# The adapters' stage of a two-layer kernel, taken out of its own stage and spread over the two attentions beside it

## The edit

The stage of its own is gone. For batches 0 to 2 its TensorE work is cut into rounds ("xa" transposes, "lo" router, "hd" down product, "wt" transposes of the weights, "wb" their spread over rows, "up" up product, "xb" transposes for the second attention), each run as the side round of one step of the first attention, from step 80 to step 124. The VectorE operations behind a round run where a side round's result is taken; the layer norms and the choice of the experts (the same operations, on four tiles at a time instead of sixteen, in six parts) stand behind `invert` in steps 75 to 124. ScalarE takes the square roots and gelus between its exponentials. For batch 3 all of this, with Wo of batch 3, stands in units -2 to 8 of the second attention. The first projections of the second attention are issued while the first one still finishes its last product, its weights are loaded from unit 28 on, and the zeros of its value tiles are written earlier. In every unit of the second attention the query projection now stands behind the fourth scores and the key projection behind the fifth; ScalarE splits both after all five exponentials. Its buffers were moved to other places: the bank of queries is 7, results go to banks 4 and 6, and the probabilities have the other half of pT.

```diff
+ADAPTER_STEPS = {80: ("xa", 0), 81: ("lo", 0), 82: ("hd", 0), 88: ("wt", 0), 89: ("wb", 0), 90: ("up", 0),
+                 92: ("xa", 1), 93: ("lo", 1), 94: ("hd", 1), 100: ("wt", 1), 106: ("wb", 1), 108: ("up", 1),
+                 109: ("xa", 2), 110: ("lo", 2), 112: ("hd", 2), 117: ("wt", 2), 118: ("wb", 2), 119: ("up", 2),
+                 122: ("xb", 0), 123: ("xb", 1), 124: ("xb", 2)}
+ADAPTER_EARLY = {0: "lo", 3: "wt", 4: "wb", 5: "up", 8: "xb"}
+ADAPTER_LATE = {-1: "xa", 0: "hd"}
...
-        QB, KB, OB = 4, 5, 6
+        QB, KB, OB = 7, T1, (4, 6)
...
-            sp.wait_ge(s["wo_last"], QT)
+            sp.wait_ge(s["pv_done"], UNITS0 - VP)
...
+            def adapter_round(kind, c):
+
+                if kind in ("xa", "xb"):
+                    pe.wait_ge(s["ln1_ready" if kind == "xa" else "ln2_ready"], c + 1)
+                    for t in range(QT):
+                        last = tr(ps[:, T1, t * P:(t + 1) * P], xn[:, QT * c + t, :], ident)
+                elif kind == "lo":
+                    pe.wait_ge(s["xa_done"], c + 1)
+                    for t in range(QT):
+                        last = mm(ps[:, T1, t * E:(t + 1) * E], turned_x[:, t * P:(t + 1) * P], wr0[:], start=True, stop=True)
+                elif kind == "hd":
+                    last = mm(ps[:, T1, :], wd[:].rearrange("p e r -> p (e r)"), turned_x, start=True, stop=True)
+                elif kind == "wt":
+                    pe.wait_ge(s["aw_done"], c + 1)
+                    for t in range(QT):
+                        last = tr(ps[0:E, T1, t * P:(t + 1) * P], adapter_wgt[:, t, :], ident)
+                elif kind == "wb":
+                    pe.wait_ge(s["wT_done"], c + 1)
+                    last = mm(ps[:, T1, :], expert_of_row, wT, start=True, stop=True)
+                else:
+                    pe.wait_ge(s["hw_done"], c + 1)
+                    for t in range(QT):
+                        o = ps[:, T1, t * P:(t + 1) * P]
+                        mm(o, hidden[:, t * P:(t + 1) * P], wu[:], start=True, stop=False)
+                        last = mm(o, wT[:, t * P:(t + 1) * P], bu[:], start=False, stop=True)
+                return last
...
-            pe.wait_ge(s["o_done"], UNITS0)
-            for t in range(QT):
-                for j in range(PAIRS):
-                    last = mm(ps[:, t, 0:P], big[:, (UNITS0 - PAIRS + j) % RING, t * P:(t + 1) * P], wo0[:, j, :],
-                              start=(j == 0), stop=(j == PAIRS - 1))
-                last.then_inc(s["wo_last"], 1)
...
-            for c in range(B - 1):
-                transpose_xn(0, c)
-            pe.wait_ge(s["x1_done"], QT)
-            for c in range(B - 1):
-                router(c, wr0, c + 1)
-            transpose_xn(0, B - 1)
-            router(B - 1, wr0, B)
...
-            def adapters_up(c):
-                pe.wait_ge(s["hw_done"], c + 1)
-                pe.wait_ge(s["h_gelu"], B)
-                for t in range(QT * c, QT * c + QT):
-                    o = ps[:, 4 + c, (t % QT) * P:(t % QT + 1) * P]
-                    mm(o, hidden[:, t * P:(t + 1) * P], wu[:], start=True, stop=False)
-                    last = mm(o, wT[:, t * P:(t + 1) * P], bu[:], start=False, stop=True)
-                last.then_inc(s["up_done"], 1)
-
-            for c in range(3):
-                adapters_up(c)
-            transpose_xn(1, 0)
-            adapters_up(3)
...
                 soon = 0 <= u + 1 < UNITS1
                 if ahead:
                     max1(z, 0)
-                if next_one:
-                    q1_proj(y)
+                if u == -2:
+                    pe.wait_ge(s["o_done"], UNITS0)
+                    for t in range(QT):
+                        for j in range(PAIRS):
+                            last = mm(ps[:, OB[0], t * P:(t + 1) * P], big[:, (UNITS0 - PAIRS + j) % RING, t * P:(t + 1) * P],
+                                      wo0[:, j, :], start=(j == 0), stop=(j == PAIRS - 1))
+                    last.then_inc(s["wo_last"], 1)
+                if u in ADAPTER_EARLY:
+                    kb_free(ADAPTER_EARLY[u], B - 1, 0)
+                    adapter_round(ADAPTER_EARLY[u], B - 1).then_inc(s["side_done"], 1)
                 if now:
                     scores1(u, 2)
                 if ahead:
                 if now:
                     scores1(u, 3)
                 if next_one:
-                    kv1_proj(y)
+                    q1_proj(y)
                 if ahead:
                     max1(z, 2)
                 if now:
                     scores1(u, 4)
+                if next_one:
+                    kv1_proj(y)
+                if now:
                     pv1(u)
...
+                if u in ADAPTER_LATE:
+                    kb_free(ADAPTER_LATE[u], B - 1, 0)
+                    adapter_round(ADAPTER_LATE[u], B - 1).then_inc(s["side_done"], 1)
+                if extra_of(u) is not None:
+                    kb_free(*extra_of(u))
                     extra(*extra_of(u), KB)
...
+                if t == STEPS + 1:
+                    pe.wait_ge(s["second_loaded"], 16 * LOADS1)
+                    q1_proj(0)
+                    pe.wait_ge(s["ev1"], STEPS)
+                    kv1_proj(0)
...
+                if t in (77, 108, 121):
+                    roots(*{77: (0, 2 * QT), 108: (2 * QT, 3 * QT), 121: (0, 3 * QT)}[t])
+                if ADAPTER_STEPS.get(t - 1, ("", 0))[0] == "lo":
+                    adapter_gates(ADAPTER_STEPS[t - 1][1])
+                if ADAPTER_STEPS.get(t - 1, ("", 0))[0] == "hd":
+                    adapter_gelu(ADAPTER_STEPS[t - 1][1])
...
                     exps1(u, 1)
                     exps1(u, 2)
+                if now:
+                    exps1(u, 3)
+                    exps1(u, 4)
                 if y < UNITS1:
                     q1_split(y)
-                if now:
-                    exps1(u, 3)
-                if y < UNITS1:
                     k1_split(y)
-                if now:
-                    exps1(u, 4)
+                if u in (-2, 6):
+                    roots(NT - QT, NT)
+                if u == 0:
+                    adapter_gates(B - 1)
+                    adapter_gelu(B - 1)
...
+            def adapter_out(kind, c):
+
+                if kind == "xa":
+                    dve.wait_ge(s["kv_split"], 2 * B)
+                    tc(turned_x, ps[:, T1, :]).then_inc(s["xa_done"], 1)
+                elif kind == "lo":
+                    lg, red = adapter_routing[0], adapter_red
+                    tt(lg, ps[:, T1, 0:QT * E].rearrange("p (t e) -> p t e", e=E),
+                       br[:].unsqueeze(1).broadcast_to([P, QT, E]), ALU.add).then_inc(s["lo_done"], 1)
+                    dve.wait_ge(s["lo_done"], c + 1)
+                    link(dve, rd(red, lg, AX.X, ALU.max))
+                    tt(lg, lg, red.unsqueeze(2).broadcast_to([P, QT, E]), ALU.subtract).then_inc(s["lg_shifted"], 1)
+                elif kind == "hd":
+                    ts(hidden, ps[:, T1, :], cols[:, 4:5], None, ALU.add).then_inc(s["hd_done"], 1)
+                elif kind == "wt":
+                    tc(wT, ps[0:E, T1, :]).then_inc(s["wT_done"], 1)
+                    for t in range(QT * c, QT * c + QT):
+                        ins = stt(x[:, t, :], xn[:, t, :], wsum[:, t:t + 1], x[:, t, :], ALU.mult, ALU.add)
+                    link(dve, ins)
+                elif kind == "wb":
+                    dve.wait_ge(s["h_gelu"], c + 1)
+                    tt(hidden, hidden, ps[:, T1, :], ALU.mult).then_inc(s["hw_done"], 1)
+                elif kind == "up":
+                    xb = x[:, QT * c:QT * (c + 1), :]
+                    tt(xb, xb, ps[:, T1, :].rearrange("p (t d) -> p t d", t=QT), ALU.add).then_inc(s["x2_done"], 1)
+                else:
+                    tc(xnT[:, c * S:(c + 1) * S], ps[:, T1, :]).then_inc(s["xnT_done"], 1)
...
+            def adapters_between(t):
+
+                if t in (75, 76, 107):
+                    c = {75: 0, 76: 1, 107: 2}[t]
+                    dve.wait_ge(s["wo_added"], QT * (c + 1))
+                    ln_moments(c, {75: None, 76: (0, 2 * QT), 107: (2 * QT, 3 * QT)}[t])
+                if t in (78, 109):
+                    inverse(*{78: (0, 2 * QT), 109: (2 * QT, 3 * QT)}[t])
+                if t in (78, 79, 109):
+                    ln_apply({78: 0, 79: 1, 109: 2}[t], "ln1_ready")
+                for c, first in enumerate((83, 95, 112)):
+                    if first <= t < first + 6:
+                        adapter_weights(c, t - first + 1)
+                if t in (92, 111, 120):
+                    c = {92: 0, 111: 1, 120: 2}[t]
+                    dve.wait_ge(s["x2_done"], c + 1)
+                    ln_moments(c, {92: None, 111: None, 120: (0, 3 * QT)}[t])
+                if t == 122:
+                    inverse(0, 3 * QT)
+                if t in (122, 123, 124):
+                    ln_apply(t - 122, "ln2_ready")
...
+            def unit1(u):
```

(174 more changed lines are left out.)

371 lines of the change are left out of this document (136 added, 235 removed).

## What the kernel has to compute

```python
# x (4, 512, 128), ctx_1024 (4, 154, 128), all float32
x = x + L0_xattn(ctx_1024, layernorm(x), ...)   # 16 heads of 64; keys: context and tokens (154 + 512)
x = x + L0_ffn(layernorm(x), ...)               # the adapters: 8 experts of rank 16, top 2
x = x + L1_xattn(layernorm(x), ctx_1024, ...)   # 16 heads of 8; keys: 154 of the context, masked
x = x + L1_ffn(layernorm(x), ...)               # 8 experts of width 352, top 2

def L0_ffn(x, Wr, br, Wd, bd, Wu, bu):          # the adapters
    gates = softmax(x @ Wr + br)
    vals, idx = top_k(gates, 2)
    vals = vals / sum(vals)
    for e in range(8):
        w = sum(vals * (idx == e))
        h = gelu(x @ Wd[e] + bd[e])             # 128 -> 16, tanh form
        out += w * (x + h @ Wu[e] + bu[e])      # 16 -> 128
```

## Where the time went without the edit

| what | value |
|---|---|
| the kernel before, median of 3 runs | 1154.03 us |
| the profiled execution, its own time | 1153.61 us |
| span of the profiled execution | 1151.8 us |
| TensorE matmul busy | 1068.4 us (93%) |
| TensorE weight load busy | 727.6 us (63%) |
| VectorE busy | 665.9 us (58%) |
| ScalarE busy | 588.1 us (51%) |
| GpSimd busy | 177.8 us (15%) |
| chain that ended last | PE 86%, DVE 7%, ACT 4%, issue 2%, DMA 1% |

### Its profile

How to read it: one execution, slowest core, us unless ns; L and a number is a source line. 1 busy time by engine, 2 the same in 40 slices (tenths; PEclk the granted TensorE clock), 3 DMA queues, 4 the chain that set the end, 5 groups by cost and what they waited for, 6 DMA issues and landing times.

```text
span 1151.8 us, 18380 instructions
## 1 busy us (share of the span) xinstructions
PE 1068.4 (93%) x6720; PEld 727.6 (63%) x6720; DVE 665.9 (58%) x1413; ACT 588.1 (51%) x1186; POOL 177.8 (15%) x515
## 2 busy tenths in 40 slices
PE   1899999999999999999999998968887699999998
PEld 1566666666666666666766655644444478888887
DVE  5666666656656566666556647556665565444443
ACT  0466666656666656666566643046665432222222
POOL 4321211112111112111111100024222000000000
PEclk9999999999999999999999997579999799999999
DMA  6000000000000000000000002000000000000001
GB/s 151 1 1 1 1 1 1 2 1 1 1 1 1 1 1 1 1 1 2 1 1 1 1 1 63 1 0 1 1 1 1 1 1 20 19 19 19 19 20 37
DMA packets 22752, 11.49 MB, mean 10 GB/s; under 512 B 7841, under 2 KB 22289, under 8 KB 22673
## 3 DMA queue, kind: packets, MB, share of 16 engines
q1 hardware_dynamic: 19553, 8.86, 3.0%
q10 hardware_dynamic: 3120, 1.57, 0.5%
HBM read 9.38 MB, written 1.05 MB: 9 GB/s over the span
## 4 chain that ended last, share of the span: by engine, by line
PE 86%; DVE 7%; ACT 4%; issue 2%; DMA 1%; POOL 0%; SPq 0%; DVEq 0%; ACTq 0%
PE ps L512 16%; PE ps L473 12%; PE ps L486 11%; PE ps L788 7%; PE ps L494 4%; PE ps L780 4%; PE ps L782 4%; PE ps L781 4%; PE ps L415 2%; PE ps L416 2%; PE ps L417 2%; PE ps L452 2%; PE ps L612 2%; ACT pT L917 2%; PE ps L675 1%
## 5 line engine op out<-in xcount | busy, mean ns | idle before, releaser
L1141 DVE TENSOR_REDUCE nmax<-ps 128x1 f32<-128x666 f32 x256 | 206.0, 846 | 94.6 <-PE ps L473 94.6
L845 ACT ACTIVATE prob<-ps,nmax 128x666 f32<-128x666 f32 x256 | 207.4, 820 | 11.5 <-DVE nmax L1141 11.5
L512 PE MATMUL ps<-pT,v 128*64 128x512 f32 x768 | 192.4, 609 | 0.7 <-DVE big L1160 0.7
L486 PEld LDWEIGHTS ps<-consts,prob 128*128 128x128 f32 x1024 | 110.0, 141 | 107.9 <-ACT prob L845 67.3
L1154 DVE COPY pT<-ps 128x512 f32<-128x512 f32 x128 | 88.6, 692 | 149.3 <-PE ps L486 149.3
L473 PE MATMUL ps<-qk 64*128 64x334 f32 x1536 | 155.6, 334 | 1.2 <-issue 0.8
L861 ACT COPY pT<-ps 128x512 f32<-128x512 f32 x128 | 75.0, 586 | 154.9 <-PE ps L496 154.9
L486 PE MATMUL ps<-consts,prob 128*128 128x128 f32 x1024 | 141.0, 280 | 4.8 <-DVE v L1128 4.6
L473 PEld LDWEIGHTS ps<-qk 64*128 64x128 f32 x1536 | 119.6, 189 | 36.3 <-issue 26.8
L1447 POOL COPY prob_tail<-prob 128x26 f32<-128x26 f32 x256 | 53.1, 207 | 401.0 <-ACT prob L845 401.0
L1005 ACT ACTIVATE pT<-ps 128x512 f32<-128x512 f32 x64 | 38.3, 598 | 132.3 <-PE ps L782 125.9
(11 more groups left out here) (199 smaller groups left out, 1550.8 us busy)
## 6 DMA issues: line engine op xcount, KB each, us to landing
v<-in_L_ffn_w_dram SPq DMA_DIRECT2D x8, 176.0 KB, 2.3
v<-in_L_ffn_v_dram SPq DMA_DIRECT2D x8, 176.0 KB, 2.3
big<-in_L_xattn_Wkv_dram ACTq DMA_DIRECT2D x2, 512.0 KB, 9.7
v<-in_L_ffn_w_dram SPq DMA_DIRECT2D x16, 64.0 KB, 2.3
out_dram<-big SPq DMA_DIRECT2D x4, 256.0 KB, 2.3
x<-in_x_dram SPq DMA_DIRECT2D x1, 768.0 KB, 10.1
big<-in_L_xattn_Wq_dram ACTq DMA_DIRECT2D x1, 512.0 KB, 5.8
wo<-in_L_xattn_Wo_dram SPq DMA_DIRECT2D x1, 512.0 KB
```

The source lines that it names most:

```text
L486: last = tr(ps[:, T0 + h, k * P:(k + 1) * P], prob[:, t % 3, h, k * P:(k + 1) * P], ident)
L512: last = mm(ps[DH0 * h:DH0 * h + DH0, PVB, :], v0[:, u // VP % 2, k, P * (u % VP) + DH0 * h:P * (u % VP) + DH0 * h + DH0], pT[:, u % 2, i, ...
L845: af(prob[:, t % 3, h, :].rearrange("p (c k) -> p c k", c=2), scores_view(h), ACT.Exp, bias=nmax[:, t % 3, h:h + 1], accum_out=den[:, t % ...
L1141: rd(nmax[:, t % 3, h:h + 1], scores_view(h), AX.XY, ALU.max, negate=True).then_inc(s["m_done"], 1)
```

## On the chip

Change in run time: +1.6%.

The changed kernel takes 1172.41 us, the median of 4 runs (1169.09 to 1174.52), against 1152.97 us before in the same comparison (1151.42 to 1155.2): a ratio of 1.0164 with a 95% interval of 1.0133 to 1.0196, so 19.4 us slower. The forecast was 1140 us, with a range of 1120 to 1160. The profiled execution of after took 1174.52 us, with a span of 1172.3 us.

A forecast was written before the change was run, and what follows sets the result against it. The prediction saw a stage of about 79 us between the attentions, mostly at a low clock, that no attention work overlaps. Its terms, -54 + 30 + 10 = -14 us, gave 1140 us, with 1120 to 1160 eight times in ten.

The forecast's parts named there:

- the late projections: Second attention: later projections free the scores but delay the keys' spreading; net effect counted as nothing.
- The saving between the attentions: Between the attentions: filling the stage that no attention work overlaps removes about 54 us.
- the 79 us of the prediction: From Wo of batch 3 to the second attention's first exponential: about 79 us, most at a low granted clock.
- the 28 assumed: Filling of the second attention's pipeline, with Wo and layer norm of batch 3 inside: estimated 28 us, has to stay.
- The cost in the first attention: First attention grows by 30 us: rounds 14, ScalarE's table changes 8, VectorE's added work about 8.
- The cost of a round: First attention: about 0.7 us per round, from steps with a 16-matmul Wo round; 21 rounds are 14 us.
- The cost of batch 3 in the second attention: Second attention: batch 3 costs about 10 us, on the same grounds as the first attention's additions.
- The strongest rival in the forecast: Additions hit the maximum-exponential-scores loop without overlap: 45 us first attention, 15 second; about 1168 us; slower by over 0.3%: 0.19.

## Afterwards

### Why the prediction was wrong

The forecast was 1140 us, made of three terms: 54 us saved between the attentions, 30 us added in the first attention and 10 us in the second. The measured time is 1172.4 us, against 1153.0 us before.

**The step that failed: the late projections, counted as nothing.** Late projections is the new order inside each unit of the second attention: the query and key projections behind the fourth and fifth scores, ScalarE's splits of them behind all five exponentials, VectorE's slots behind the fourth maximum. The prediction held that this frees the scores and delays GpSimd's spreading of the keys, and set the two against each other without a number from a unit's own rows. But projection, split, slots, spreading and the first maximum two units on are one loop, and the main cause of the slowdown is this order. With the early projections put back and all of the moved work left where it is, the kernel takes 1150.4 us, 22 us less, and is 0.3% faster than before; with the late projections alone put into the kernel before, that goes from 1153.9 to 1181.3 us. The trace of before had the rows for it: GpSimd ended the keys' spreading for unit 9 at 828.87, and the first scores for the maximum read it at 829.63. The slack was 0.76 us there, 1.2 us at most and 0.10 us in the first unit of a batch, and the new order put two more exponentials of 0.8 us each ahead of the query split and one more ahead of the key split. After, TensorE starts 0.10 us behind the spreading in each of units 3 to 15. With the late projections alone in the kernel before, a unit takes 9.3 us at the full clock in place of 8.4, and eight of the sixteen take 10.6 to 13.3 us, at a mean granted clock that parts at the level of 1.2 GHz pull down to 0.74 to 0.85. How much of the 27 us is the lower clock's is not measured. Of the 27 us, ScalarE's and VectorE's order alone gives 16, and there too TensorE starts 0.10 us behind the spreading in each of these units. TensorE's order alone gives 10, with the distances of before; this part does not go through the spreading, and its cause is open.

**The saving between the attentions was right.** It was put at 54 us and is 59.8 us: 81.6 us before, 21.8 us after. That the 79 us of the prediction come near 81.6 is in part luck, since both ends were read some us late. The first exponential of unit 0 stands at 768.94 and not at 773.30; the row of 773.30 belongs to a later one of the same unit. And Wo of batch 3 starts at 688.02, 12 us ahead of the statistics at 699.91 and not 6. From the first projection at 747.21, the filling before took 21.7 us and not 26. After, the filling with Wo of batch 3 inside it (7.4 us on the chain) runs from the first projection at 717.70 to the first exponential at 746.87, 29.2 us against the 28 assumed; but 7.4 us of it lie ahead of the end of the first attention, where the prediction had put a few.

**The cost in the first attention was of the right kind and too small**: 30 us against 38.2. The cost of a round was taken from that of Wo rounds (0.7 us for 16 matmuls). That fails for the "up" rounds, which multiply the gelu's result with wu and the weights of the experts with the bias bu. The timeline of after, at one:

```profile
504.04 0.39 PE L516 MATMUL ps<-wu,kvc 128*128 128x128 f32 x2
...
506.43 0.49 PE L516 MATMUL ps<-wu,kvc 128*128 128x128 f32 x2
...
506.85 0.48 PE L517 MATMUL ps<-bu,kvf 8*128 8x128 f32 x2
507.26 3.60 PE L572 MATMUL ps<-pT,v 128*64 128x512 f32 x8
```

From 504.04 to 507.26 the round holds TensorE for 3.2 us, about half of it the matmuls with bu, whose eight rows take as long (0.48 us) as the 128 rows of wu (0.49 us). Then the granted clock falls to 1.2 GHz, and the product with the values behind it takes 3.60 us in place of 1.94. Windows of what follows the round, of the round itself, and of what follows the second such round (columns: stretch, length, busy us and instructions of PE, PEld, DVE, ACT and POOL, granted clock, DMA share, GB/s):

```profile
507.30:510.60 3.30, 3.30 (x9) 0.73 (x8) 1.10 (x2) 0.00 (x0) 0.00 (x0) 0.50 0.00 0
504.00:507.20 3.20, 3.20 (x18) 2.30 (x16) 1.26 (x2) 2.19 (x5) 0.41 (x2) 1.00 0.02 5
613.10:616.40 3.30, 3.30 (x11) 1.07 (x8) 0.86 (x2) 0.34 (x2) 0.20 (x1) 0.50 0.02 5
```

The clock is 1.00 in the round and 0.50 right behind it. From the first scores of one step to those of the next, the three steps with these rounds grew by 4.8, 4.8 and 3.1 us, 12.7 of the 37 us that the steps from 75 on gained; the clock fell behind the first two. The round does not bring the fall each time: the run without batch 3's adapters has the same first attention, there the clock stayed at 1.00 behind all three rounds, each step grew by 3.1 us, and the stretch took 303.5 us in place of 306.7; without batch 3's adapters and with early projections it fell behind the third round alone. So such a round costs 3.1 us, and a fall of the clock 1.7 us more; why it falls in one execution and not in another is open. The other 24 us lie in the other rounds, the choice of the experts, the layer norms and ScalarE's tables, and were not told apart; 12 table loads of 1.28 us stand in this stretch, as the prediction counted.

**The cost of batch 3 in the second attention was put at half of its size**: 10 us against 21.9, the difference between the run with early projections (1150.4 us) and the same without batch 3's adapters (1128.5 us). Beside late projections it is 14.4 us. The prediction took the grounds of the first attention; here every piece stands in a loop between engines. Unit 0, with one gelu and its two table loads of 1.28 us between its exponentials, took 15.8 us in place of 8.6 with either order, and 8.7 or 9.4 us without batch 3's adapters.

**The strongest rival in the forecast** was 1168 us, from 45 us in the first attention and 15 us for batch 3 with 0.5 us a unit for the late keys. The total comes within 4 us of the measurement (1172.4), but its shares don't: the first attention grew by 38.2 us, and what comes from unit 0 on by 42.5 (30.1, 10.3 and 2.1) where the rival had 23, and the saving was 59.8 us and not 54. So its nearness is in part luck.

So the account is: -59.8 us between the attentions, +38.2 in the first, +27.4 for the late projections (measured alone in the kernel before) and +14.4 for batch 3 beside them, in sum 20.2 us, against 19.4 measured. The terms are not independent: beside batch 3's adapters the late order costs 22.0 us, and without them 29.5. Of these terms only the late projections are a choice apart from the move.

### What to carry to other kernels

Before an operation is moved inside a software pipeline, follow its result once around to the engine that uses it last, and read the slack there; here it was 0.76 us in many units, behind GpSimd, the least busy engine, and an order that looked like a free swap of ScalarE's work cost more than the whole move gained. A stage that lies open at a low clock is worth filling, but work put into a stage that is itself bound comes back at nearly its own length: 60 us of an open stage became 56 us elsewhere (59.8 less the 3.5 that the move wins with the early projections). Test a change made of two ideas one idea at a time: half of this one alone was a gain of 0.3%, the other half alone a loss of 2.3%.

### What the runs showed of the hardware

A small VectorE operation with two inputs in SBUF waits out a GpSimd operation that runs beside it. In the choice of the experts the same operation on 128x32 elements took 0.19 to 0.28 us in the first attention and 0.99 and 1.21 us in three places of units 1 and 2, each time beside an operation of GpSimd, and each ended 0.04 to 0.05 us behind the end of that operation. The reduction between them, with one input, took 0.18 us all the same. Timelines of VectorE and GpSimd after:

```profile
772.56 1.21 POOL L1584 TENSOR_TENSOR ws<-pT,consts 128x616 fp32r<-128x616 f32 x1 [7.19 <-DVE pT L1305]
...
772.82 0.99 DVE L1205 TENSOR_TENSOR kvf<-kvf,red 128x32 f32<-128x32 f32 x1
...
774.04 1.28 POOL L1591 TENSOR_TENSOR pT<-pT,v 104x512 f32<-104x512 f32 x1
...
774.16 0.18 DVE L1208 TENSOR_REDUCE red<-kvf 128x4 f32<-128x32 f32 x1
774.38 0.99 DVE L1209 TENSOR_TENSOR kvf<-kvf,red 128x32 f32<-128x32 f32 x1
...
786.77 1.21 POOL L1584 TENSOR_TENSOR ws<-pT,consts 128x616 fp32r<-128x616 f32 x1 [11.45 <-DVE pT L1305]
...
786.82 1.21 DVE L1209 TENSOR_TENSOR kvf<-kvf,red 128x32 f32<-128x32 f32 x1
```

The Trainium skill ("SBUF — State Buffer", "SBUF: two separate sides") says that VectorE with two SBUF inputs and GpSimd share a pair of ports, and that whichever starts first holds it for its whole instruction; these rows agree. It cost about 2.4 us in these three places and is no part of the main cause.

Each of ScalarE's 12 table loads in the first attention took 1.28 us, started 0.02 us behind the operation before it, and the next operation started 0.01 us behind it: in this trace a switch costs no more than the load itself.

The other surprise is how much time stands at the lower clock once the units are longer. The same TensorE work of the second attention ran at a mean granted clock of 0.97 in units of 8.4 us. With the late projections alone, four units of 9.3 us ran at 1.00, and eight of 10.6 to 13.3 us at 0.74 to 0.85.
